# Another place in the round for every step of a three-stage pipeline

## The chip, the cores and the metric

The kernel runs on one core of one Trainium2 chip. The metric is the device time of one launch in microseconds (us), the median over several launches.

## The reference

An input x of 32 sequences, each of 256 tokens by 128 features, goes through four sublayers. Each ends with a residual sum and a layer norm. In short:

```python
x1 = norm(x  + mamba(x))       # in-projection, conv of 4 taps, silu; selective scan over 256 steps, 16 states; out-projection
x2 = norm(x1 + moe(x1))        # router weights; 8 experts: silu(x1@Wg) * (x1@Wu) @ Wd, weighted sum
x3 = norm(x2 + attention(x2))  # linear attention with a decay of 0.9 a step and a denominator
x4 = norm(x3 + mlp(x3) + peer(x3))
# peer: 4 heads find the best 8 of 128x128 key pairs, weight 8 of 2048 experts each with
#       silu(x3 . down) * softmax(scores), and sum up their rows of "up"
```

All of it is float32 and the output is x4 for the 32 sequences. No sequence depends on another.

## The kernel before, in words

The work on one sequence is cut in three stages. **mixer** makes x1, **middle** makes x2 and x3, and **picks** makes x4. Each stage is cut in steps, and a step has the same name on all engines. Time is organised in rounds of `ROUND = 48` slots. In round i the stage picks works on sequence i, while middle and mixer work on later ones. `LEAD` says by how many slots a stage is ahead: at a slot, a stage is at place (slot + lead) mod 48 of sequence i + (slot + lead) div 48. Each step has a place, written as a constant (`CONV = 2`, or a tuple with one place for each of its repetitions, as `SCAN` for its eight).

Slots are no times. `weave` runs on each engine when the program is built. It goes through the slots and lets each stage issue the instructions of this slot, so the places only give the order of the instructions of each engine. `PE_ORDER`, `ACT_ORDER` and `DVE_ORDER` say which stage goes first within a slot (GpSimd follows `DVE_ORDER`). At run time each engine goes through its list in order, and waits on semaphores for what an instruction needs. On VectorE the pieces of the stages of one slot alternate, at each `yield`.

Single buffers tie the engines together. The mixer has two banks of PSUM (`b_ps`, `c_ps`), the middle has `mid[0]`, `mid[1]` and `mid_acc`, and picks has `pick_ps[0]`, `pick_ps[1]` and `pick_sum`. A stage starts on a sequence when it is through with the sequence before, or nearly so. The steps that the prediction names:

- Mixer. The input is turned (`x_in turn`, L791) and copied; `CONV` is 8 matmuls; `xs`, `z` are two silu activations; `PROJ` and `DT` are matmuls; a chain of ScalarE makes softplus (`dt_sum` to `dt_soft`, L659 to L668, with a table load); VectorE makes `delta` and `du` (L1038, L1041); TensorE turns du; ScalarE makes 16 `dA` (L678, step `DECAYS`). Then for each pair c of the 16 states: `FEED` (4 activations `dBu_t`, L634), `TURN` (4 transposes), `SCAN` (one scan of VectorE, L1049), `STATE_C` (GpSimd: a product L561 and, from c = 1, a sum L567). At the end `y_sum` (L572), `MIX_OUT` (matmuls), statistics (L1026 to L1031), four small operations of GpSimd (L577 to L582) and `MIX_NORM` (L622).
- Middle. x1 turned, `LOGITS`, `DISTANCES`, `FALLOFF` and `WEIGHTS` (small operations), then for each expert e: `EXPERT_IN` (2 matmuls), `EXPERT_ACT` (silu, L705), `EXPERT_MUL` (two products, L1129), `EXPERT_TURN` (2 transposes and a copy to `e_h`), `EXPERT_OUT` (2 matmuls). Then `MOE_VAR`, `MOE_NORM`, `X2_TURN`, `QKV`, `SCORES`, `PROBS` (L1138), `ATTEND`, `ATTN_VAR`, `ATTN_NORM`.
- Picks. x3 turned, `SIM` (4 matmuls with copies), `KEYS_TOP` (MAX8, L1166) and `KEYS_NAME` (FIND_INDEX8, L1177), `PAIRS` (L1186 to L1204), `NAME_EXPERTS` (L1213 to L1256), `TO_SLOTS` (L1263 to L1286), `DOTS` (8 times 2 matmuls and a silu, L745), `MLP_IN` and `MLP_MUL` (L749, L1351), `HOT` (L1299) and `PICKED` (L1314, L1317) for each half of the tokens, then eight times `SPREAD` (16 matmuls into `pick_ps`) and `COEF` (a product, L1329), `SUM_START`, eight times `SUM_EXPERTS` (4 matmuls), `PICKS_VAR` and `PICKS_NORM`.

`SPREAD` n waits for the product `MLP_MUL` n + 2 where n is 0 or 1, and else for `COEF` n - 2. Expert e + 2 waits for `e_h` of expert e. SyncE issues, for each mixer sequence, the fetch of the next x (once x_in is turned), the save and the spreading of c, and the store of x4.

Of the kernel before, what the change touches and what calls it, by code (L numbers as in the profile page):

```python
# [39 lines left out]


ROUND = 48
LEAD = dict(picks=0, middle=65, mixer=128)
FIRST_ROUND = (LEAD["mixer"] + ROUND - 1) // ROUND
PE_ORDER = ("mixer", "picks", "middle")
ACT_ORDER = ("middle", "mixer", "picks")
DVE_ORDER = ("mixer", "middle", "picks")

CONV = 2
PROJ = 3  # L50
DT = 3
DELTA = 6
DECAYS = 11
SCAN = (18, 19, 23, 28, 30, 34, 35, 37)
TURN = (16, 19, 22, 26, 28, 33, 35, 36)
STATE_C = (15, 18, 26, 28, 28, 33, 36, 38)
FEED = (11, 13, 16, 18, 22, 26, 33, 33)
MIX_OUT = 39
MIX_VAR = 40
MIX_NORM = 47  # L60

LOGITS = 1
DISTANCES = 3
FALLOFF = 2
WEIGHTS = 3
EXPERT_IN = (4, 4, 9, 10, 13, 15, 19, 24)
EXPERT_ACT = (4, 4, 9, 9, 14, 15, 20, 26)
EXPERT_MUL = (4, 4, 8, 10, 16, 18, 21, 26)
EXPERT_TURN = (8, 8, 11, 12, 18, 20, 27, 30)
EXPERT_OUT = (11, 11, 20, 22, 26, 27, 31, 31)  # L70
MOE_VAR = 31
MOE_NORM = 34
X2_TURN = 38
QKV = 43
SCORES = 44
PROBS = 42
ATTEND = 44
ATTN_VAR = 44
ATTN_NORM = 47

SIM = (2, 3, 4, 4)
KEYS_TOP = (5, 5)
KEYS_NAME = (5, 6)
PAIRS = 6
NAME_EXPERTS = 11
TO_SLOTS = 14
DOTS = (5, 6, 6, 6, 6, 6, 6, 9)
MLP_IN = (7, 13, 16, 18)
MLP_MUL = (11, 14, 15, 17)
HOT = (14, 23)  # L90
PICKED = (15, 26)
SPREAD = (20, 20, 23, 23, 31, 32, 32, 32)
COEF = (21, 21, 23, 26, 29, 29, 30, 34)
SUM_START = (27, 34)
SUM_EXPERTS = (29, 29, 29, 31, 35, 35, 38, 38)
PICKS_VAR = 39
PICKS_NORM = 43

E_RING = 4
RING = 4  # L100
# [54 lines left out]
def weave(steps, i, NB=None):  # L155
# [3 lines left out]
    for slot in range(ROUND):  # L159
        begun = []  # L160
        for stage in steps:
            ahead, place = divmod(slot + LEAD[stage], ROUND)
            if NB is None or 0 <= i + ahead < NB:
# [21 lines left out]
def build(nc, d, out):  # L185
    NB = d["x"].shape[0]
    with ExitStack() as ctx:
# [350 lines left out]
        def _(pool):  # L538
# [10 lines left out]
            def mixer(b, slot):  # L549
                for c in due(STATE_C, slot):  # L550
                    pool.wait_ge(scanned.sem, scanned.at(b, c + 1))
# [12 lines left out]
                    if c > 0:  # L564
                        pool.wait_ge(c_used.sem, c_used.at(b, c + 1))
                        pool.wait_ge(pair_added.sem, pair_added.at(b, c - 1))
                        pool.tensor_tensor(y_pair[:], y_pair[:], product, ALU.add).then_inc(pair_added.sem, 1)  # L567
                if slot == STATE_C[-1]:
                    pool.wait_ge(pair_added.sem, pair_added.at(b))
# [3 lines left out]
                        .then_inc(y_summed.sem, 1)  # L573
                if slot == MIX_VAR:
                    _, mean_var, var_eps, minus_mean, rstd, shift = norm_a
# [30 lines left out]

            steps = {stage: dict(mixer=mixer, middle=middle, picks=picks)[stage] for stage in DVE_ORDER}
            weave(steps, -FIRST_ROUND, NB)
# [5 lines left out]
        def _(act):  # L614
# [23 lines left out]
            def mixer(b, slot):  # L638
                act_a.at(b)
                if slot == 0:  # L640
                    act.wait_ge(x_transposed.sem, x_transposed.at(b))
                    copy(x_t[:, 1:T + 1], b_ps[:, 0:T]).then_inc(x_t_ready.sem, 1)
                if slot == CONV:
                    act.wait_ge(conv_done.sem, conv_done.at(b))
                    for half, dst in ((0, xs), (1, z)):
                        act.activation(dst[:], c_ps[:, half * T:(half + 1) * T], ACT.Silu,
                                       bias=conv_b[:, half:half + 1]).then_inc(xz_ready.sem, 1)
                if slot == PROJ:
                    act.wait_ge(proj_done.sem, proj_done.at(b))
# [5 lines left out]
                    copy(x_dbl[0:RANK + 2 * STATES], b_ps[0:RANK + 2 * STATES, T:2 * T]).then_inc(x_dbl_ready.sem, 1)  # L655
                if slot == DT:

# [11 lines left out]
                    act_a.end()  # L669
                if slot == DECAYS:  # L670
                    act.wait_ge(delta_ready.sem, delta_ready.at(b))

                    act.wait_ge(scanned.sem, scanned.at(b, 0))
                    for n in range(STATES):
                        if n == 3:
# [3 lines left out]
                            .then_inc(dA_ready.sem, 1)  # L679
                for c in due(FEED, slot):  # L680
                    scan_input(b, c)

                if slot == MIX_NORM:
                    act.wait_ge(mix_rstd.sem, mix_rstd.at(b))
# [86 lines left out]
            act.wait_ge(consts_vec.sem, consts_vec.at(0))  # L771
            steps = {stage: dict(mixer=mixer, middle=middle, picks=picks)[stage] for stage in ACT_ORDER}
            weave(steps, -FIRST_ROUND, NB)
# [10 lines left out]
        def _(pe):  # L784
# [14 lines left out]
            def mixer(b, slot):  # L799
                if slot == 0:  # L800
# [3 lines left out]
                    to_columns(b_ps, x_in).then_inc(x_transposed.sem, 1)  # L804
                if slot == CONV:
                    pe.wait_ge(x_t_ready.sem, x_t_ready.at(b))
# [6 lines left out]
                    last.then_inc(conv_done.sem, 1)  # L813
                if slot == PROJ:
                    pe.wait_ge(xz_ready.sem, xz_ready.at(b))
# [3 lines left out]
                    mm(b_ps[0:RANK + 2 * STATES, T:2 * T], w_dbl[:], xs[:]).then_inc(proj_done.sem, 1)  # L819
                if slot == DT:  # L820
                    pe.wait_ge(b_tok_ready.sem, b_tok_ready.at(b))
                    pe.wait_ge(x_dbl_ready.sem, x_dbl_ready.at(b))
                    mm(c_ps[:, 0:T], w_dt[0:RANK], x_dbl[0:RANK]).then_inc(dt_done.sem, 1)
                if slot == DECAYS:
                    pe.wait_ge(du_ready.sem, du_ready.at(b))

                    to_columns(b_ps, du[:].rearrange("p (h n) -> p h n", h=H)).then_inc(du_turned.sem, 1)
                for c in due(TURN, slot):
                    if c == 0:
# [8 lines left out]
                    turn_input(c).then_inc(b_ready.sem, 1)  # L838
                if slot == MIX_OUT:

# [10 lines left out]
            def middle(b, slot):  # L851
# [5 lines left out]
                if slot == LOGITS:  # L857
# [3 lines left out]
                    last.then_inc(logits_done.sem, 1)  # L861
                for e in due(EXPERT_IN, slot):
                    if e == 0:
# [9 lines left out]
                    last.then_inc(gu_done.sem, 1)  # L873
                for e in due(EXPERT_TURN, slot):
                    pe.wait_ge(e_w_ready.sem, e_w_ready.at(b, e + 1))
# [123 lines left out]
            pe.wait_ge(consts_pool.sem, consts_pool.at(0))  # L999
            steps = {stage: dict(mixer=mixer, middle=middle, picks=picks)[stage] for stage in PE_ORDER}  # L1000
            weave(steps, -FIRST_ROUND, NB)
# [15 lines left out]
        def _(vec):  # L1017
# [15 lines left out]
            def mixer(b, slot):  # L1033
                own = vec_a
                own.at(b)
                if slot == DELTA:
                    vec.wait_ge(dt_log_ready.sem, dt_log_ready.at(b))
# [3 lines left out]
                    vec.tensor_tensor(du[:], delta[:], xs[:], ALU.mult).then_inc(du_ready.sem, 1)  # L1041
                for c in due(SCAN, slot):

# [7 lines left out]
                    yield  # L1051
                if slot == MIX_VAR:
                    own.begin()
# [4 lines left out]
            def middle(b, slot):  # L1058
                own = vec_b
                own.at(b)  # L1060
                if slot == DISTANCES:
                    own.begin()
# [12 lines left out]
                        .then_inc(dist_ready.sem, 1)  # L1075
                if slot == WEIGHTS:
                    vec.wait_ge(fall_ready.sem, fall_ready.at(b))
# [377 lines left out]
```

## Time and profile before

| | |
|---|---|
| median of 3 launches | 2219.83 us (2219.22 to 2221.12) |
| the profiled launch | 2221.2 us, of which the span of its instructions 2219.1 us |
| TensorE, matmuls | 1931.5 us busy, 87% |
| VectorE | 1803.9 us, 81% |
| ScalarE | 1399.1 us, 63% |
| GpSimd | 795.5 us, 36% |
| mean granted TensorE clock | 0.959 of full speed |

The span is 32 sequences in a pipeline, with a start in which only the mixer has work and an end in which only picks has. Busy time of matmuls is modelled at their ends, so that consecutive ones overlap in the profile; the time that a step holds its engine is better read from its start to the start of the next.

### The profile page before, as it was taken

What the parts mean: (1) busy time and instruction counts of PE and PEld (TensorE: products, weight loads), DVE (VectorE), ACT (ScalarE), POOL (GpSimd) and SP (SyncE); (2) the same over time, 40 slices, a digit from 0 to 9 for tenths busy, and PEclk for the clock granted to TensorE, in tenths of its full rate; (3) what the DMA queues carried; (4) which work ended last, traced back from release to release, by engine and by line L of the source; (5) the groups of instructions that cost most, each with busy time, mean ns of one, the idle gap of its engine ahead of it and who ended that gap; (6) DMA issues with size and microseconds to landing.
All of it is one profiled execution on the core that took longest, in us unless ns stands there. A gap on an engine that the chain in (4) does not pass through costs nothing.

```text
span 2219.1 us, 43190 instructions
## 1 busy us (share of the span) xinstructions
PE 1931.5 (87%) x14768; PEld 1614.7 (73%) x14768; DVE 1803.9 (81%) x5975; ACT 1399.1 (63%) x3622; POOL 795.5 (36%) x1036
## 2 busy tenths in 40 slices
PE   4568899988889998888999888899988889998886
PEld 2457777777777777777787777778777777777664
DVE  4338888888888888888888888888888888888876
ACT  4556666666666666666666666667666666766332
POOL 3332444332344433234443323444432344442200
PEclk7679999999999999999999999999999999999998
DMA  6111100111110011111001111101111110111000
GB/s 189 41 41 42 44 20 30 42 44 42 44 44 15 35 42 44 42 44 44 11 37 44 44 42 44 44 6 41 44 44 42 44 44 6 41 44 42 1 3 5
DMA packets 33366, 86.87 MB, mean 39 GB/s; under 512 B 4150, under 2 KB 27772, under 8 KB 28796
## 3 DMA queue, kind: packets, MB, share of 16 engines
q1 hardware_dynamic: 32352, 83.91, 10.2%
q8 instruction: 117, 1.92, 0.4%
q14 instruction: 101, 0.83, 0.1%
q10 hardware_dynamic: 796, 0.22, 0.0%
HBM read 79.40 MB, written 4.72 MB: 38 GB/s over the span
## 4 chain that ended last, share of the span: by engine, by line
PE 43%; POOL 15%; ACT 14%; issue 13%; DVE 13%; POOLq 0%; DVEq 0%; ACTq 0%
PE pick_sum L786 12%; POOL y_pair L567 10%; PE pick L786 8%; PE mid L786 7%; PE c_ps L786 7%; PE b_ps L786 4%; DVE hot_lo L1299 3%; POOL state_c L561 2%; PE b_ps L791 2%; DVE dots L1329 2%; PE mid_acc L786 2%; ACT L663 2%; DVE hot_hi L1299 2%; ACT L749 2%; ACT L752 2%
## 5 line engine op out<-in xcount | busy, mean ns | idle before, releaser
L561 POOL TENSOR_TENSOR state_c<-state,c_all 128x512 f32<-128x512 f32 x224 | 285.1, 1273 | 143.0 <-DVE state L1049 143.0
L634 ACT ACTIVATE dBu_t<-du_t,b_tok 128x128 f32<-128x128 f32 x1024 | 318.2, 391 | 1.7 <-DVE hi_names L1402 1.4
L589 POOL TENSOR_TENSOR minus_mean_middle<-zero,mean_var_middle 128x2 f32<-128x2 f32 x64 | 12.5, 195 | 804.2 <-DVE mean_var_middle L1031 804.2
L567 POOL TENSOR_TENSOR y_pair<-y_pair,state_c 128x512 f32<-128x512 f32 x224 | 284.8, 1271 | 17.6
L786 PE MATMUL mid<-moe_gu,x_t 128*128 128x256 f32 x1024 | 254.2, 387 | 5.1 <-ACT e_h L616 3.8
L786 PE MATMUL pick_sum<-w_up,dots 128*128 128x128 f32 x2048 | 252.0, 276 | 2.4 <-DVE dots L1329 2.4
L786 PE MATMUL pick<-x_t,w_down 128*128 128x256 f32 x1024 | 245.7, 388 | 0.0
L786 PEld LDWEIGHTS pick_sum<-w_up,dots 128*128 128x128 f32 x2048 | 238.7, 192 | 2.9 <-DVE dots L1329 2.9
L786 PEld LDWEIGHTS mid<-moe_gu,x_t 128*128 128x128 f32 x1024 | 189.0, 192 | 48.4 <-ACT e_h L616 22.1
L786 PEld LDWEIGHTS pick<-x_t,w_down 128*128 128x128 f32 x1024 | 178.8, 189 | 60.9 <-ACT sim L616 21.0
L1329 DVE TENSOR_TENSOR dots<-pick,dots 128x512 f32<-128x512 f32 x256 | 169.8, 682 | 64.4 <-PE pick L786 63.8
L745 ACT ACTIVATE dots<-pick 128x512 f32<-128x512 f32 x256 | 153.0, 598 | 97.8 <-PE pick L786 97.8
L1049 DVE TENSOR_TENSOR_SCAN state<-dA,b_ps 128x512 f32<-128x512 f32 x128 | 155.7, 1217 | 71.9 <-issue 53.8
L1129 DVE SCALAR_TENSOR_TENSOR e_w<-e_silu,w_tok,mid 128x128 f32<-128x128 f32 x512 | 149.0, 338 | 51.3 <-ACT e_silu L705 50.3
L786 PE MATMUL pick<-pick,hot_lo 128*128 128x64 f16 x4096 | 158.1, 197 | 30.8 <-DVE pick L1317 16.8
L786 PEld LDWEIGHTS pick<-pick,hot_lo 128*128 128x128 f16 x4096 | 143.4, 101 | 56.8 <-DVE pick L1317 26.1
L678 ACT ACTIVATE dA<-delta 128x255 f32<-128x255 f32 x512 | 163.5, 419 | 1.1 <-DVE delta L1038 1.1
L786 PE MATMUL mid_acc<-moe_d,e_h 128*128 128x128 f32 x1024 | 154.0, 278 | 10.5 <-ACT e_h L616 10.5
L1049 DVE TENSOR_TENSOR_SCAN state<-dA,c_ps 128x512 f32<-128x512 f32 x128 | 155.7, 1217 | 7.4 <-issue 7.3
L705 ACT ACTIVATE e_silu<-mid 128x256 f32<-128x256 f32 x256 | 94.5, 382 | 96.0 <-PE mid L786 95.7
L786 PEld LDWEIGHTS mid_acc<-moe_d,e_h 128*128 128x128 f32 x1024 | 136.8, 191 | 19.8 <-ACT e_h L616 16.6
L1299 DVE TENSOR_TENSOR hot_lo<-lo_names,lo 128x4096 f16<-128x4096 f16 x64 | 146.3, 2285 | 0.0
(214 smaller groups left out, 4237.0 us busy)
## 6 DMA issues: line engine op xcount, KB each, us to landing
c_all<-c_dram SPq DMA_DIRECT2D x32, 2048.0 KB, 7.4
x_in<-in_x SPq DMA_DIRECT2D x32, 128.0 KB, 2.1
out<-x SPq DMA_DIRECT2D x32, 128.0 KB, 1.8
w_down<-in_down_t SPq DMA_DIRECT2D x1, 1024.0 KB, 7.2
hot_lo<-in_expert_lo SPq DMA_DIRECT2D x1, 1024.0 KB, 7.6
moe_gu<-in_moe_Wg SPq DMA_DIRECT2D x1, 512.0 KB, 4.5
moe_gu<-in_moe_Wu SPq DMA_DIRECT2D x1, 512.0 KB, 5.9
moe_d<-in_moe_Wd SPq DMA_DIRECT2D x1, 512.0 KB, 7.0
```

Source lines behind the costliest of these rows:

```text
L561: pool.tensor_tensor(product, state[:, c % RING], c_all[:, 2 * c:2 * c + 2].rearrange("p n t -> p (n t)"), ALU.mult)\
L567: pool.tensor_tensor(y_pair[:], y_pair[:], product, ALU.add).then_inc(pair_added.sem, 1)
L634: last = act.activation(dBu_t[:, c % 2, n, h], du_t[:, h], ACT.Copy, scale=b_tok[:, h, 2 * c + n:2 * c + n + 1])
L663: act.preload_act_table_set("natural_log_exp_and_others")
L678: act.activation(dA[:, n, 1:T], delta[:, 1:T], ACT.Exp, scale=-float(n + 1))\
L705: act.activation(e_silu[:, e % 2], mid_tiles[e % 2][:, :, 0], ACT.Silu).then_inc(e_silu_ready.sem, 1)
L745: act.activation(dots[:, 2 * c:2 * c + 2], pick_ps[c % 2][:].rearrange("p (a t) -> p a t", a=2), ACT.Silu).then_inc(dots_ready.sem, 1)
L786: return pe.matmul(dst, lhs, rhs, start=start, stop=stop)
L1049: vec.tensor_tensor_scan(state[:, c % RING], dA[:, 2 * c:2 * c + 2].rearrange("p n t -> p (n t)"), scan_ps[c % 2][:], 0.0, ALU.mult, ALU.a ...
L1129: last = vec.scalar_tensor_tensor(e_w[:, e % 2, h], e_silu[:, e % 2, h], w_tok[:, h, e:e + 1], mid_tiles[e % 2][:, h, 1], ALU.mult, ALU.mult)
L1299: vec.tensor_tensor(hot[:].rearrange("p g (n e) -> p g n e", e=2), names[:].rearrange("p (n e) -> p n e", e=2).unsqueeze(1).broadcast_to(m ...
L1329: vec.tensor_tensor(part, cells, part, ALU.mult).then_inc(coef_ready.sem, 1)
```

## The change

Only constants are changed: the leads of middle and mixer, the order of the stages within a slot on the engines, and the place of nearly all steps. No instruction is added or removed, and no buffer, semaphore or wait is another.

```diff
 ROUND = 48
-LEAD = dict(picks=0, middle=65, mixer=128)
+LEAD = dict(picks=0, middle=59, mixer=127)
-PE_ORDER = ("mixer", "picks", "middle")
-ACT_ORDER = ("middle", "mixer", "picks")
-DVE_ORDER = ("mixer", "middle", "picks")
+PE_ORDER = ("mixer", "middle", "picks")
+ACT_ORDER = ("mixer", "middle", "picks")
+DVE_ORDER = ("picks", "mixer", "middle")
-CONV = 2
-PROJ = 3
-DT = 3
-DELTA = 6
-DECAYS = 11
-SCAN = (18, 19, 23, 28, 30, 34, 35, 37)
-TURN = (16, 19, 22, 26, 28, 33, 35, 36)
-STATE_C = (15, 18, 26, 28, 28, 33, 36, 38)
-FEED = (11, 13, 16, 18, 22, 26, 33, 33)
-MIX_OUT = 39
-MIX_VAR = 40
-MIX_NORM = 47
+PE_ORDER = ("mixer", "middle", "picks")
+ACT_ORDER = ("mixer", "middle", "picks")
+DVE_ORDER = ("picks", "mixer", "middle")
+
+CONV = 5
+PROJ = 6
+DT = 7
+DELTA = 15
+DECAYS = 13
+SCAN = (20, 21, 22, 30, 32, 33, 36, 40)
+TURN = (18, 19, 21, 28, 28, 31, 33, 37)
+STATE_C = (20, 26, 28, 35, 35, 39, 39, 42)
+FEED = (15, 16, 17, 21, 27, 27, 31, 32)
+MIX_OUT = 45
+MIX_VAR = 45
+MIX_NORM = 46
-DISTANCES = 3
+DISTANCES = 4
-WEIGHTS = 3
-EXPERT_IN = (4, 4, 9, 10, 13, 15, 19, 24)
-EXPERT_ACT = (4, 4, 9, 9, 14, 15, 20, 26)
-EXPERT_MUL = (4, 4, 8, 10, 16, 18, 21, 26)
-EXPERT_TURN = (8, 8, 11, 12, 18, 20, 27, 30)
-EXPERT_OUT = (11, 11, 20, 22, 26, 27, 31, 31)
-MOE_VAR = 31
-MOE_NORM = 34
-X2_TURN = 38
-QKV = 43
-SCORES = 44
-PROBS = 42
-ATTEND = 44
-ATTN_VAR = 44
-ATTN_NORM = 47
-
-SIM = (2, 3, 4, 4)
-KEYS_TOP = (5, 5)
-KEYS_NAME = (5, 6)
-PAIRS = 6
-NAME_EXPERTS = 11
-TO_SLOTS = 14
-DOTS = (5, 6, 6, 6, 6, 6, 6, 9)
-MLP_IN = (7, 13, 16, 18)
-MLP_MUL = (11, 14, 15, 17)
-HOT = (14, 23)
-PICKED = (15, 26)
-SPREAD = (20, 20, 23, 23, 31, 32, 32, 32)
-COEF = (21, 21, 23, 26, 29, 29, 30, 34)
-SUM_START = (27, 34)
-SUM_EXPERTS = (29, 29, 29, 31, 35, 35, 38, 38)
-PICKS_VAR = 39
-PICKS_NORM = 43
+WEIGHTS = 4
+EXPERT_IN = (3, 3, 12, 16, 17, 23, 24, 31)
+EXPERT_ACT = (4, 9, 12, 14, 18, 25, 25, 29)
+EXPERT_MUL = (9, 10, 15, 20, 20, 27, 27, 38)
+EXPERT_TURN = (8, 11, 16, 20, 22, 26, 33, 33)
+EXPERT_OUT = (10, 14, 20, 22, 29, 32, 35, 35)
+MOE_VAR = 40
+MOE_NORM = 37
+X2_TURN = 37
+QKV = 39
+SCORES = 42
+PROBS = 45
+ATTEND = 43
+ATTN_VAR = 46
+ATTN_NORM = 45
+
+SIM = (2, 2, 2, 2)
+KEYS_TOP = (6, 11)
+KEYS_NAME = (6, 13)
+PAIRS = 13
+NAME_EXPERTS = 16
+TO_SLOTS = 19
+DOTS = (5, 7, 7, 8, 11, 14, 14, 15)
+MLP_IN = (15, 20, 22, 23)
+MLP_MUL = (18, 25, 30, 31)
+HOT = (28, 33)
+PICKED = (28, 34)
+SPREAD = (25, 25, 25, 26, 33, 35, 38, 38)
+COEF = (32, 32, 32, 32, 37, 39, 39, 41)
+SUM_START = (28, 37)
+SUM_EXPERTS = (30, 31, 32, 34, 42, 43, 43, 43)
+PICKS_VAR = 45
+PICKS_NORM = 47
```

## Rows read from the trace of the kernel before

**Rows 1.** The page: busy time of the engines.

```profile
PE 1931.5 (87%) x14768; PEld 1614.7 (73%) x14768; DVE 1803.9 (81%) x5975; ACT 1399.1 (63%) x3622; POOL 795.5 (36%) x1036
```

**Rows 2.** Timeline of SyncE, fetches of x, the last 25 rounds after the first: start, duration.

```profile
321.62 0.38 SPq L512 DMA_DIRECT2D x_in<-in_x  x1
...
1034.03 0.38 SPq L512 DMA_DIRECT2D x_in<-in_x  x1
...
1099.72 0.38 SPq L512 DMA_DIRECT2D x_in<-in_x  x1
...
1164.01 0.38 SPq L512 DMA_DIRECT2D x_in<-in_x  x1
...
1228.57 0.38 SPq L512 DMA_DIRECT2D x_in<-in_x  x1
...
1942.22 0.38 SPq L512 DMA_DIRECT2D x_in<-in_x  x1
```

**Rows 3.** Window of one round: window, length, busy PE PEld DVE ACT POOL, clock, DMA.

```profile
1098.55:1162.84 64.29, 59.35 (x461) 50.44 (x461) 56.27 (x188) 43.60 (x114) 24.86 (x32) 0.97 0.10 38
```

**Rows 4.** Timeline of TensorE, a full stretch, then a stop.

```profile
1025.98 1.03 PE L786 MATMUL mid<-moe_gu,x_t 128*128 128x256 f32 x4
1026.85 1.03 PE L786 MATMUL pick<-x_t,w_down 128*128 128x256 f32 x4
1027.71 0.61 PE L786 MATMUL mid_acc<-moe_d,e_h 128*128 128x128 f32 x4
1028.15 0.38 PE L791 MATMUL mid<-ident,e_w 128*128 128x128 f32 x2
...
1033.34 0.66 PE L791 MATMUL b_ps<-ident,x_in 128*128 128x128 f32 x2 [1.77 <-ACT x L622]
```

**Rows 5.** Timeline of VectorE in one round, its waits: start, duration, [idle <-releaser].

```profile
1003.79 0.61 DVE L1129 SCALAR_TENSOR_TENSOR e_w<-e_silu,w_tok,mid 128x128 f32<-128x128 f32 x2 [1.10 <-ACT e_silu L705]
...
1043.77 1.29 DVE L1329 TENSOR_TENSOR dots<-pick,dots 128x512 f32<-128x512 f32 x2 [1.82 <-PE pick L786]
...
1046.70 0.43 DVE L1038 TENSOR_TENSOR delta<-dt_pos,dt_soft 128x256 f32<-128x256 f32 x1 [1.64 <-ACT dt_soft L668]
```

**Rows 6.** Timeline of ScalarE: the softplus chain, dA and the first dBu_t.

```profile
1043.12 0.47 ACT L659 ACTIVATE dt_sum<-c_ps,inv_dt 128x256 f32<-128x256 f32 x1 [0.85 <-PE c_ps L786]
...
1046.25 0.42 ACT L668 ACTIVATE dt_soft<-dt_soft 128x256 f32<-128x256 f32 x1
...
1049.77 1.03 ACT L678 ACTIVATE dA<-delta 128x255 f32<-128x255 f32 x3
...
1054.92 2.44 ACT L634 ACTIVATE dBu_t<-du_t,b_tok 128x128 f32<-128x128 f32 x8
```

**Rows 7.** Timeline of VectorE, from the first HOT to MLP_MUL 3.

```profile
1035.59 1.22 DVE L1299 TENSOR_TENSOR hot_hi<-hi_names,hi 128x2048 f16<-128x2048 f16 x1
...
1041.53 0.41 DVE L1351 TENSOR_TENSOR m_h<-m_silu,pick 128x256 f32<-128x256 f32 x1
```

**Rows 8.** Timeline of GpSimd, from the picks norm to y_sum (six products and sums between).

```profile
1005.27 0.19 POOL L600 TENSOR_TENSOR minus_mean_picks<-zero,mean_var_picks 128x2 f32<-128x2 f32 x1 [2.03 <-DVE mean_var_picks L1031]
...
1022.23 0.73 POOL L572 TENSOR_TENSOR y_sum<-y_pair 128x256 f32<-128x256 f32 x1
```

**Rows 9.** Windows in which the clock fell: TensorE at half speed.

```profile
1034.00:1037.00 3.00, 3.00 (x9) 2.37 (x9) 2.86 (x9) 1.47 (x4) 0.77 (x2) 0.55 0.18 49
1109.00:1112.00 3.00, 3.00 (x45) 2.91 (x43) 2.10 (x5) 2.15 (x5) 0.00 (x0) 0.53 1.10 426
```

**Rows 10.** The page, DMA issues: KB each, median us to landing.

```profile
c_all<-c_dram SPq DMA_DIRECT2D x32, 2048.0 KB, 7.4
```

**Rows 11.** The tile shift_mixer on GpSimd, duration ns min/median/max.

```profile
L582 POOL TENSOR_TENSOR shift_mixer<-minus_mean_mixer,rstd_mixer x32: 194/524/529, 66.3 to 2068.0; 128x2 f32<-128x2 f32 x32
```

**Rows 12.** Timeline of GpSimd, one shift_mixer.

```profile
1095.42 0.53 POOL L582 TENSOR_TENSOR shift_mixer<-minus_mean_mixer,rstd_mixer 128x2 f32<-128x2 f32 x1
```

**Rows 13.** Timeline of VectorE at the same time.

```profile
1095.20 0.69 DVE L1222 TENSOR_TENSOR rank_hot<-iota,rank 128x1024 f16<-128x1024 f16 x1
```

## Prediction

> **What bounds the kernel now.** I read the page first, then the granted clock, then the fetches of SyncE (which give the length of a round), then the waits and the timelines of the four engines through one round. The page says that no engine is full: TensorE 87%, VectorE 81% [rows 1]. From one fetch of x to the next is one round. The 25 rounds between the two fetches shown take 1942.22 - 321.62 = 1620.6 us, 64.8 us each [rows 2]. In a round TensorE is busy for 59.4 us by its modelled ends, VectorE for 56.3 us [rows 3]. TensorE's real hold is less. The two matmuls of an EXPERT_IN hold it from one start to the next for 0.87 us, those of an EXPERT_OUT 0.44 [rows 4]. With each step of the round counted so (DOTS, SIM and MLP_IN as EXPERT_IN, CONV as four of them, SUM_EXPERTS as two EXPERT_OUT, a turn as half of one), I reach 55 us at full clock. So TensorE stands still or at half clock for nearly 10 us of a round. VectorE, counted start to start, holds about 57.3 us: HOT and PICKED 2 x 5.61, MAX8 and FIND_INDEX8 2 x 3.8, PAIRS and NAME_EXPERTS 3.8 each, TO_SLOTS 2.0, scans 8 x 1.14, EXPERT_MUL 8 x 0.53, COEF 8 x 0.60, MLP_MUL 4 x 0.33, DISTANCES and WEIGHTS 3.9, ATTN_VAR 1.8, PROBS 0.5, delta and du 0.8, the other statistics 2.4. So it waits for 7.5 us. The largest waits are a COEF for a SPREAD (1.82), delta for softplus (1.64) and a product for its silu (1.10), 4.6 us together [rows 5]. So the kernel is bound by its order: each engine in turn waits in its list for a step that another has behind something else. The floor of any order is VectorE's 57.3 us.
>
> **The change, part by part.** It removes and adds nothing; every instruction costs what it did. What counts is the sum of the waits in the new lists. I wrote out the list of each engine from the constants and walked one full round, with holds from start to start, and the first start of a step put at the latest of: its engine free, each input ended plus the lag that the rows show (0.02 to 0.14 us). Time 0 is the start of the product MLP_MUL 2 on VectorE.
>
> Stretch one, 0 to 8.3. VectorE issues MLP_MUL 2 and 3, free at 0.66. TensorE has been standing since -1.3 and starts SPREAD 0 when the first product ends (0.45), and it ends at 1.08; COEF 0 starts at 1.10: a wait of 0.44. The softplus chain holds ScalarE for 1046.25 + 0.42 - 1043.12 = 3.55 us [rows 6] from -1.80, so delta starts at 1.78: a wait of 0.08, where it was 1.64. COEF 1, du, COEF 2, COEF 3 end the stretch at 4.26. HOT takes 1.14 + 2.20 more, to 7.60 (HOT, PICKED and one product hold VectorE for 1041.53 - 1035.59 = 5.94 us, of which the product is 0.33 [rows 7]). Meanwhile the x2 norm comes behind the softplus chain on ScalarE: x2 turned at 2.64, QKV from 3.56, SUM_START 0, du turned, SUM_EXPERTS 0, and SCORES ends at 8.30. PROBS waits 0.72.
>
> Stretch two, 8.3 to 23.3. PROBS, PICKED 1 and ATTN_VAR run through to 12.89, COEF 4 to 13.49. On ScalarE q, k, v end at 6.33; dA and du_t hold 1054.92 - 49.77 - 1000 = 5.15 us, then each dBu_t 1.22 [rows 6], so turn 0 ends at 13.49: just in time for scan 0. Scan 1 waits 0.13, scan 2 0.06. After COEF 7 and DISTANCES the weights wait 0.36 for FALLOFF. TensorE ends the last SUM_EXPERTS at 23.23, and the statistics of picks wait 0.09. Before, there were three waits of 1.0 to 1.8 us in these steps.
>
> Stretch three, 23.3 to 45.1. GpSimd gets the mean and variance at 24.2. In the list after it stand the norm of picks, then products 2 to 7 and y_sum, as before, and these took 1022.23 + 0.73 - 1005.27 = 17.69 us [rows 8]. So y_sum ends at 41.9. TensorE reaches MIX_OUT at 42.7, with its own waits on the way (SIM 2 0.3, EXPERT_OUT 3 0.3) and 0.8 us to spare over GpSimd. MIX_OUT ends at 44.96. VectorE waits 1.19 for silu 2 (ScalarE has the x4 norm, two dBu_t and copies ahead of it), and then runs scan 5 and 6, all of MAX8 and FIND_INDEX8, scan 7 and two experts, and comes to the statistics of the mixer at 45.07. Here three engines arrive within 0.9 us of one another.
>
> Stretch four, 45.1 to the end. The norm of the mixer takes GpSimd 1.7 us and ScalarE 0.8; x_in is turned at 48.7; CONV waits for nothing but the copy behind the softmax activation's table load, starts at 51.6 and is through at 55.1; PROJ, MLP_IN 3 and DT follow to 58.8, the last EXPERT_OUT to 59.6. In this stretch TensorE stood for 1.77 us before [rows 4], now for some 0.7. VectorE has NAME_EXPERTS, TO_SLOTS, HOT 0, PICKED 0 (5.61 us by [rows 7]) and the middle's statistics in a row, with one wait of 0.3 us for a silu, and is back at MLP_MUL 2 at 60.7.
>
> The waits of VectorE are 0.44 + 0.08 + 0.72 + 0.13 + 0.06 + 0.36 + 0.09 + 1.19 + 0.3, with small change 3.4 us; with its 57.3 us that is 60.7 us at full clock, which is the walk's own end.
>
> The clock. In the three rounds after 1034 TensorE fell twice from its full to its half clock (2.4 and 1.2 GHz), 0.55 and 0.53 in the 3 us windows [rows 9], after it had stood 1.77 us the first time [rows 4]. These rounds last 65.7 us with the fall at their start, on CONV; 64.3 with it at SPREAD; 64.6 without one [rows 2]. So a fall on the path costs 1.3 us, and one elsewhere nothing. In the new order TensorE stands longest (1.8 us) right before SPREAD 0, and what follows, up to SCORES, is on the path. A fall there stretches SPREAD and QKV by up to 1.5 us. At one round in two that is 0.7 us; bounds are 0 and 1.5. I take 61.4 us.
>
> The moved DMAs stay hidden: x_dbl is made at -2.8 and the spread c is first read at 14.8. Its transfer takes 7.4 us [rows 10], which leaves 10 us for the small save ahead of it on SyncE's queue. The fetch of x and the store have most of a round, as they had.
>
> The sum. Some 29.5 rounds' worth of the span runs at the steady length (25 of [rows 2], two before them, the last mixer round, and about half of what the rest of start and end would give). 29.5 x (64.8 - 61.4) = 100 us. From the profiled launch's 2221.2 us (span 2219.1) that leaves 2121; the median of the runs shown lies 1.4 us lower, so 2120.
>
> **The rivals.**
> 1. VectorE and GpSimd in each other's way. GpSimd's shift_mixer, on 2 numbers a partition, takes 194 ns at least and 524 at the median [rows 11]. The one shown starts while VectorE is in rank_hot, a product of two inputs in SBUF, and ends 0.06 us after it [rows 12, 13]: it stood behind it. Before, the two operations of PAIRS that add `top` to `top` began after y_sum. In the walk they come at 41.25, while y_sum (0.73 us [rows 8]) runs from 41.2 to 41.9. If they stand behind it, VectorE loses 0.65 us on the path; the round is 62.05 us and the time 2120 + 29.5 x 0.65 = 2139 (2125 to 2155). Against it: 0.7 us of shift in either list, and they miss each other. The Trainium skill, SBUF — State Buffer, section "Who interferes with whom", says that a VectorE instruction with two SBUF inputs contends with a GpSimd instruction that reads SBUF, and the later one is blocked until the first is through. By that rule this case comes about wherever the two overlap; the row of shift_mixer agrees with it.
> 2. Waits that the walk misses. The three engines meet at MIX_OUT with 0.8 us of slack, and nowhere is there more than 1 or 2. A lag of 0.1 us more on some fifteen to thirty handovers gives rounds of 62.2 to 64.3 us: 2145 to 2205. For it: 55 us of TensorE in 61 leave little air. Against it: each lag is from the rows.
> 3. Slower than before, by the clock. TensorE now has several short stops around SPREAD 0 to 3. If it falls to the half clock more than once a round, each fall costs 1.3 to 1.5 us, since nothing has slack. It decides from three falls a round (60.7 + 3 x 1.4 = 64.9); with four the round is 66.3 us, and the time 2220 + 29.5 x 1.5 = 2264. For it: a stop of 1.8 us is left, as long as the one before a fall in [rows 4]. Against it: TensorE stands for less in all, and there was less than one fall a round.
> 4. No change: GpSimd's chain behind the statistics of picks (17.69 us [rows 8]) sets the round. It would need to start 4.9 us later than in my walk (the 0.8 of slack and the 4.1 of gain), by a wait in SUM_EXPERTS, whose last four now stand in one block. Then 2215 to 2224.
> 5. Better than the walk: hardly a fall of the clock, and holds a little shorter, 60.5 us or less: under 2095.
>
> **How the numbers follow.** The walk with its clock term (60.5 to 62.2 us, 2095 to 2145) 0.41; the port 0.20; waits missed 0.20; slower by the clock 0.10; no change 0.04; better 0.05. The likeliest gives 2120. The range reaches to all but the better case, no change, the slower one and the edge of the missed waits: 2092 to 2200. Within 0.2% (4.4 us, about what a measurement can tell from no change) 0.04, slower 0.10, faster 0.41 + 0.20 + 0.20 + 0.05 = 0.86.
>
> **What the profile of the changed kernel would show.** Fetches 61.4 us apart. VectorE at 85% or more of the span; TensorE with its longest stop before SPREAD 0, and none of 1.77 us before x_in. Delta without a wait; the longest wait of VectorE that of silu 2, some 1.2 us, then PROBS 0.7. y_sum ending just before MIX_OUT. A pair operation of 1 us beside y_sum shows the port. I am wrong if GpSimd's chain starts late, if MIX_OUT or a turn waits for more than 1 us, or if half-clock windows come more than once a round.

## The result, and the profile after

The changed kernel takes 2115.52 us (median of 4 launches, 2112.91 to 2116.56); the kernel before, on the same chip, 2220.47 us. The ratio is 0.9525, with a 95% interval of 0.9509 to 0.9542: 4.75% faster. The forecast was 2120 us, in a range of 2092 to 2200.

The page of the changed kernel, first the busy time of the engines over the span of 2114.4 us:

```profile
span 2114.4 us, 43190 instructions
...
PE 1896.4 (90%) x14768; PEld 1616.6 (76%) x14768; DVE 1808.1 (86%) x5975; ACT 1374.5 (65%) x3622; POOL 791.2 (37%) x1036
```

The instructions are the same in number, and VectorE's busy time is what it was [rows 1]. Only its share has risen, from 81 to 86%, since the span is shorter. TensorE's modelled busy time is 35 us less. What makes up these 35 us is not shown; the mean granted clock is nearly the same, 0.962 where it was 0.959.

SyncE's timeline gives the rounds. The same fetches as in [rows 2]:

```profile
309.67 0.38 SPq L512 DMA_DIRECT2D x_in<-in_x  x1
...
1045.99 0.38 SPq L512 DMA_DIRECT2D x_in<-in_x  x1
...
1107.20 0.38 SPq L512 DMA_DIRECT2D x_in<-in_x  x1
...
1289.59 0.38 SPq L512 DMA_DIRECT2D x_in<-in_x  x1
...
1351.82 0.38 SPq L512 DMA_DIRECT2D x_in<-in_x  x1
...
1842.50 0.38 SPq L512 DMA_DIRECT2D x_in<-in_x  x1
```

25 rounds take 1842.50 - 309.67 = 1532.8 us, 61.31 us each, where it was 64.82. Sixteen of them last 60.7 to 61.2 us (60.82 on average) and nine 62.1 to 62.25, as the one from 1289.59. So 25 x 3.51 = 88 us of the gain are made in these rounds, 12 us before the first of them (309.67 against 321.62), and 5 us after the last (2114.4 - 1842.50 = 271.9 against 2219.1 - 1942.22 = 276.9).

VectorE's timeline of one round, only its waits and what stands around GpSimd's y_sum (the second number is the duration, the bracket the wait before it):

```profile
1005.03 0.56 DVE L1138 TENSOR_TENSOR probs<-mid_acc,decay 128x384 f32<-128x384 f32 x1 [0.37 <-PE mid_acc L786]
...
1016.11 0.17 DVE L1070 TENSOR_SCALAR off_center<-inh 128x16 f32<-128x16 f32 x1
...
1016.89 0.18 DVE L1078 SCALAR_TENSOR_TENSOR zone_w<-inh,near 128x16 f32<-128x16 f32 x1 [0.39 <-ACT fall L700]
...
1019.93 0.49 DVE L1026 BATCH_NORM_STATS2 stats_picks<-pick_sum 128x6 f32<-128x128 f32 x2 [0.35 <-PE pick_sum L786]
...
1026.40 0.61 DVE L1129 SCALAR_TENSOR_TENSOR e_w<-e_silu,w_tok,mid 128x128 f32<-128x128 f32 x2 [0.98 <-ACT e_silu L705]
...
1037.93 0.74 DVE L1186 TENSOR_TENSOR pair<-top 128x256 f32<-128x256 f32 x2
1038.71 0.68 DVE L1192 CAST key<-top_i 128x128 f16<-128x128 uint32 x1
...
1057.61 0.72 DVE L1351 TENSOR_TENSOR m_h<-m_silu,pick 128x256 f32<-128x256 f32 x2
1058.88 0.69 DVE L1329 TENSOR_TENSOR dots<-pick,dots 128x512 f32<-128x512 f32 x1 [0.55 <-PE pick L786]
1059.49 0.41 DVE L1038 TENSOR_TENSOR delta<-dt_pos,dt_soft 128x256 f32<-128x256 f32 x1
```

Against [rows 5]: delta no longer waits, and the longest wait left is the one for silu 2, 0.98 us. The prediction's time 0 is 1057.61 here.

The first COEF waits 0.55 us, and [rows 5] has 1.82 for it, but that row is of a round that begins at the half clock. Such were eight of the 25 rounds before. In the other seventeen this COEF waited 0.48 to 0.53 us, so nothing was gained there. What stood in round after round before, and is gone now, is delta's wait (0.78 to 1.65 us, 1.38 on average), that of a later COEF, and those of the scans. VectorE before, in a round without a fall at its start:

```profile
978.46 1.29 DVE L1329 TENSOR_TENSOR dots<-pick,dots 128x512 f32<-128x512 f32 x2 [0.48 <-PE pick L786]
...
992.30 1.29 DVE L1329 TENSOR_TENSOR dots<-pick,dots 128x512 f32<-128x512 f32 x2 [1.00 <-PE pick L786]
...
1007.38 1.22 DVE L1049 TENSOR_TENSOR_SCAN state<-dA,b_ps 128x512 f32<-128x512 f32 x1 [0.57 <-issue]
...
1012.34 1.22 DVE L1049 TENSOR_TENSOR_SCAN state<-dA,b_ps 128x512 f32<-128x512 f32 x1 [1.13 <-issue]
```

All bracketed waits of VectorE together were 7.0 us a round on average over the 25 rounds. They are 3.2 us now, and 2.65 in a round such as the one above.

GpSimd in the round of the changed kernel shown above, from the statistics of picks to y_sum (the chain of [rows 8]):

```profile
1020.90 0.19 POOL L600 TENSOR_TENSOR minus_mean_picks<-zero,mean_var_picks 128x2 f32<-128x2 f32 x1 [5.36 <-DVE mean_var_picks L1031]
...
1037.86 1.40 POOL L572 TENSOR_TENSOR y_sum<-y_pair 128x256 f32<-128x256 f32 x1
```

And TensorE, at MIX_OUT and at the stop ahead of SPREAD 0 (what was 1.77 us ahead of x_in in [rows 4] is gone):

```profile
1039.37 0.44 PE L786 MATMUL b_ps<-w_out,y_sum 128*128 128x128 f32 x2
...
1045.58 0.38 PE L791 MATMUL b_ps<-ident,x_in 128*128 128x128 f32 x2
...
1055.61 1.16 PE L786 MATMUL mid_acc<-moe_d,e_h 128*128 128x128 f32 x8
1058.15 1.09 PE L786 MATMUL pick<-pick,hot_lo 128*128 128x64 f16 x32 [1.38 <-DVE m_h L1351]
```

A window of one of the nine long rounds, where the clock fell: its granted clock is 0.55, right behind that stop, on SPREAD and QKV (compare [rows 9]). Below it a window at the same place of a round of 60.85 us. SPREAD 0 waited the same 1.38 us there, and the clock stayed at 1.00.

```profile
1303.00:1306.00 3.00, 2.77 (x36) 2.62 (x37) 2.41 (x6) 0.98 (x3) 0.00 (x0) 0.55 0.94 388
```

```profile
1180.07 1.09 PE L786 MATMUL pick<-pick,hot_lo 128*128 128x64 f16 x32 [1.38 <-DVE m_h L1351]
```

```profile
1181.00:1184.00 3.00, 2.57 (x45) 2.11 (x42) 3.00 (x7) 1.30 (x4) 0.08 (x1) 1.00 1.01 426
```

### The profile page after: what moved, and what is told of

Same layout as the page of the kernel before. It is cut to its first block, busy times and chain, and to the rows that moved or that the text cites. A ratio compares the mean times of both kernels' runs of the same rounds, so it can differ in the third digit from the quotient of the medians.

```text
span 2114.4 us, 43190 instructions
## 1 busy us (share of the span) xinstructions
PE 1896.4 (90%) x14768; PEld 1616.6 (76%) x14768; DVE 1808.1 (86%) x5975; ACT 1374.5 (65%) x3622; POOL 791.2 (37%) x1036
## 4 chain that ended last, share of the span: by engine, by line
PE 62%; DVE 26%; issue 5%; ACT 2%; POOL 1%; DVEq 0%; POOLq 0%; ACTq 0%
PE pick L786 19%; PE pick_sum L786 11%; PE mid L786 10%; PE mid_acc L786 7%; PE c_ps L786 6%; DVE top_i L1177 4%; PE mid L791 3%; PE b_ps L791 3%; DVE e_w L1129 3%; DVE top L1166 2%; DVE pair_i L1204 2%; DVE pick L1314 2%; PE c_ps L791 2%; DVE pick L1317 2%; DVE score L1195 2%
## 5 line engine op out<-in xcount | busy, mean ns | idle before, releaser
L786 PE MATMUL mid<-moe_gu,x_t 128*128 128x256 f32 x1024 | 259.8, 387 | 0.1
L786 PE MATMUL pick_sum<-w_up,dots 128*128 128x128 f32 x2048 | 257.2, 276 | 1.8 <-DVE dots L1329 1.8
L786 PE MATMUL pick<-x_t,w_down 128*128 128x256 f32 x1024 | 251.5, 384 | 0.0
L786 PEld LDWEIGHTS pick_sum<-w_up,dots 128*128 128x128 f32 x2048 | 243.5, 192 | 3.6 <-DVE dots L1329 2.1
L786 PE MATMUL mid_acc<-moe_d,e_h 128*128 128x128 f32 x1024 | 158.9, 283 | 2.4
```

What stands on the lines that cost most here:

```text
L786: return pe.matmul(dst, lhs, rhs, start=start, stop=stop)
```

## The experiments

The theory is that of the prediction: the round is the work of VectorE and the few waits in its new list, with a term for the clock. The main rivals are that TensorE, 90% busy, is the bound, that waits simply add up, and that the port which VectorE and GpSimd share takes more than a walk by start times can see. All times below are medians beside runs of the kernel before on the same chip. "Mean round" is over the 25 rounds between the seventh and the last fetch of the profiled launch; for the changed kernel it is 61.31 us. A "fall" is a stretch in which the granted clock of TensorE is at its half level. Each of the changed kernel's nine long rounds has one, behind SPREAD 0, and the sixteen others have none. For the other kernels too the rounds with a fall are told apart from those without.

**The cast of PAIRS later.**

```diff
-                vec.tensor_copy(key_16[:], top_i[:].rearrange("p h c i -> p i (h c)")).then_inc(own.sem, own.step())
                 for h in range(H):
                     for c in range(HEADS):
                         vec.max(score[:, h, c], pair[:, h, c]).then_inc(own.sem, own.step())
+                vec.tensor_copy(key_16[:], top_i[:].rearrange("p h c i -> p i (h c)")).then_inc(own.sem, own.step())
```

> The changed kernel with one conversion of VectorE (the cast of top_i to key_16 in PAIRS) moved behind the eight MAX8 after it. In the changed kernel's trace that cast took 0.68 us beside y_sum on GpSimd, and 0.27 us before the change: 0.4 us lost on VectorE, which my walk has as the engine on the path from there to the next round. Walk: the round is 0.4 us shorter (61.3 to 60.9 us), 29.5 rounds give -12 us, about 2104 us. Rival, TensorE's full list bounds the round (90% busy): no gain, 2115 us.

Measured: 2111.97 us, ratio 0.9504 (0.9491 to 0.9517). Mean round 61.16 us, the shortest 60.29. That is a third of what I expected, and the intervals of the two kernels overlap. The traces show why it is less. In most rounds of the changed kernel y_sum and the first `pair` operation start within 0.1 us of each other, and it differs from round to round which of them is held up: y_sum takes 1.40 us in nine of the 25 rounds, the two `pair` operations 1.26 or 1.27 in thirteen, and 0.94 to 0.99 in the other three. In the round shown above y_sum took 1.40 us (0.73 alone) and the cast then 0.68 (0.28 alone). In the next round of the same launch, GpSimd and then VectorE:

```profile
1098.57 0.73 POOL L572 TENSOR_TENSOR y_sum<-y_pair 128x256 f32<-128x256 f32 x1
```

```profile
1098.65 1.27 DVE L1186 TENSOR_TENSOR pair<-top 128x256 f32<-128x256 f32 x2
1099.95 0.28 DVE L1192 CAST key<-top_i 128x128 f16<-128x128 uint32 x1
```

Here `pair` stood, for 0.53 us. VectorE loses 0.4 us by the one and 0.5 by the other outcome. Moving the cast helps only in rounds of the first kind, of which the kernel with the cast later has six in 25. Such a round of it looks like this on GpSimd and VectorE, and the next fetches are 60.29 us apart:

```profile
486.37 1.39 POOL L572 TENSOR_TENSOR y_sum<-y_pair 128x256 f32<-128x256 f32 x1
```

```profile
486.44 0.74 DVE L1186 TENSOR_TENSOR pair<-top 128x256 f32<-128x256 f32 x2
```

```profile
494.08 0.38 SPq L512 DMA_DIRECT2D x_in<-in_x  x1
...
554.37 0.38 SPq L512 DMA_DIRECT2D x_in<-in_x  x1
```

60.29 against 60.82 us in the rounds where `pair` took 1.26: what VectorE is spared there, the round is shorter by. So VectorE's list is the path at this place, and the port takes part in each round.

**Pair 2 on GpSimd earlier.**

```diff
-STATE_C = (20, 26, 28, 35, 35, 39, 39, 42)
+STATE_C = (20, 26, 27, 35, 35, 39, 39, 42)
```

> The changed kernel with STATE_C of pair 2 one slot earlier, so that GpSimd does the product and the sum of pair 2 ahead of the norm of picks, in the 5.4 us in which it stood there. Its chain behind the norm is then 2.6 us shorter and y_sum ends before PAIRS. Walk without the shared port: as with the cast moved, -12 us (2104). Rival, that is the port: product and sum now run beside the small operations of WEIGHTS, several of which have two inputs in SBUF; some of them stand behind GpSimd by up to 1.27 us each, the round gets 0.5 to 2 us longer, +3 to +45 us net (2118 to 2160). If GpSimd's chain had set the round, its 2.6 us would come back in full: 2038 us.

Measured: 2149.67 us, ratio 0.9680 (0.9666 to 0.9693): 34 us slower than the changed kernel, though GpSimd's chain behind the norm of picks is shorter by one pair and y_sum is away from PAIRS. Mean round 62.55, shortest 61.69 us. VectorE's timeline, beside the product and the sum of pair 2:

```profile
1030.60 1.16 DVE L1064 TENSOR_SCALAR r_exp<-r_exp 128x16 f32<-128x16 f32 x1
...
1032.08 1.03 DVE L1070 TENSOR_SCALAR off_center<-inh 128x16 f32<-128x16 f32 x1
```

and GpSimd's at that time:

```profile
1030.46 1.27 POOL L561 TENSOR_TENSOR state_c<-state,c_all 128x512 f32<-128x512 f32 x1
1031.81 1.27 POOL L567 TENSOR_TENSOR y_pair<-y_pair,state_c 128x512 f32<-128x512 f32 x1
```

Two operations on 16 numbers a partition, 0.17 us each when alone, start 0.14 and 0.27 us behind a GpSimd operation and end with it. That is 1.85 us of VectorE lost. It is the port, as the rival said, but on other instructions than I had named: these have one input in SBUF. The round without a fall, 61.7 us, is only 0.9 to 1.0 us longer than before this edit, for two things are spared: `pair` and the cast are not held up any more (0.74 and 0.28 us), and the statistics of picks do not wait for TensorE (0.35 us in the changed kernel). The rest of the mean round's 1.24 us is the clock, with fifteen falls in the 25 rounds where there were nine. That GpSimd's chain sets the round is refuted.

**The stop of TensorE filled.**

```diff
                 for n in due(SPREAD, slot):
+                    if n == 0:
+                        pe.wait_ge(x4_ready.sem, x4_ready.at(b, 0))
+                        for _ in range(3):
+                            mm(pick_sum[:, 0:T], mlp_g[:, 0:P], x3_t[:])
                     spread(b, n)
```

> The changed kernel with three idle matmuls of 256 columns (1.3 us in all, into a bank that is free there, no result used) in front of SPREAD 0, where TensorE stood 1.4 us. In the changed kernel's trace 8 of 27 rounds last 62.1 to 62.25 us in place of 60.8, with the half clock right behind this stop. Walk: the stop makes the clock fall; without it all rounds last 60.8, -1.3 x 9 = -12 us (about 2104). Rival, the fall comes from elsewhere or by itself: the same share of long rounds, 2115 us; and if the idle matmuls hold up SPREAD 0, up to +4 us.

Measured: 2102.7 us, ratio 0.9462 (0.9450 to 0.9475): 13 us faster than the changed kernel by doing more work. Mean round 60.95 us, and none of the 25 above 61.5. TensorE at that place:

```profile
1052.52 1.16 PE L786 MATMUL mid_acc<-moe_d,e_h 128*128 128x128 f32 x8
1053.51 1.46 PE L786 MATMUL pick_sum<-x_t,mlp_g 128*128 128x256 f32 x6
1055.05 1.09 PE L786 MATMUL pick<-pick,hot_lo 128*128 128x64 f16 x32
```

The stop is gone, and with it every fall in the 25 rounds; the clock's mean rises from 0.962 to 0.970. So the nine long rounds are the clock's, and they needed the stop of 1.4 us. The stop alone does not make a fall, since it stood in the other sixteen rounds too. Six rounds of this kernel last 61.45 us without a fall, for a reason that I did not follow.

**The longest wait of VectorE removed.**

```diff
-FEED = (15, 16, 17, 21, 27, 27, 31, 32)
+FEED = (15, 16, 17, 21, 27, 27, 31, 33)
```

> The changed kernel with FEED of pair 7 one slot later, so that on ScalarE the silu of expert 2 comes ahead of it. It was the longest wait of VectorE, 0.98 us in each round. If each wait of the busiest engine adds to the round, as my prediction added them up: -0.98 x 29.5 = -29 us (2086). A walk through the steps behind it says no gain: VectorE gets ahead by 1 us, then waits for the copies of SIM and for turn 7, both of which come 0.1 us later: 2112 to 2118 us.

Measured: 2113.48 us, ratio 0.9523 (0.9510 to 0.9536), mean round 61.24. No gain, as the walk through the next steps says. The wait for silu 2 is gone, and the MAX8 behind it, which did not wait, now waits 0.74 us for ScalarE's copies of SIM:

```profile
1028.05 1.65 DVE L1166 MAX8 top<-sim 128x8 f32<-128x128 f32 x8 [0.74 <-ACT sim L616]
```

So most of the 0.98 us was no loss of the round. Where the other 0.24 went I did not follow.

**One matmul more on TensorE.**

```diff
-                    for h in range(H):
+                    for h in ((0, 0, 1) if e == 6 else range(H)):
                         last = mm(mid[e % 2][:, h * 2 * P:(h + 1) * 2 * P], x1_t[:, h * P:(h + 1) * P],
```

> The changed kernel with one matmul of 256 columns more on TensorE, a repeat within EXPERT_IN 6 just ahead of MIX_OUT (0.43 us a round). Walk: VectorE comes to the mixer's statistics 0.55 us after MIX_OUT has ended, and TensorE stands 0.26 to 0.4 us further on, so the work is absorbed: 2115 us, at most +3. Rival, TensorE (90% busy) is the bound: 0.43 x 30 = +13, 2128 us.

Measured: 2113.98 us, ratio 0.9522 (0.9509 to 0.9535), mean round 61.31. It costs nothing, in rounds without a fall neither (60.82 us in both). TensorE is not the bound at this place.

**Three MAX8 more on VectorE.**

```diff
+                for c in range(3):
+                    vec.max(spare[:, c], sim[:, 1, c]).then_inc(own.sem, own.step())
                 vec.transpose(slot_nt[:].rearrange("p h a g -> p (h a g)"), ...)
```

(Two further lines of the edit, the buffer `spare` and the count `VEC_PICKS`, are left out here, as are the arguments at the end of the last line.)

> The changed kernel with three more MAX8 on VectorE (0.6 us a round, into a buffer that nothing reads) in TO_SLOTS, where my walk has VectorE as the path and only 0.1 us of waiting behind it. Walk: +0.5 x 29.5 = +15, 2130 us. Rival, TensorE is the bound: VectorE's work is absorbed, 2115 us.

Measured: 2119.62 us, ratio 0.9546 (0.9533 to 0.9559), mean round 61.47, shortest 60.84. It costs 0.16 us a round of the 0.6 added, a quarter of what I expected, more than the rival's nothing, and the intervals overlap a little. Part of the rest is in the changed kernel's own trace: VectorE ended the last PICKED operation and came to the middle's statistics at 1056.81, where the last EXPERT_OUT of TensorE ended at 1055.61 + 1.16 = 1056.77. Both arrive together. The walk had TensorE some 0.3 us earlier and took this place for VectorE's alone. The rounds tell more than their mean. The sixteen without a fall last 61.11 us on average, 0.29 longer than the changed kernel's, which is half of what was added. The nine with a fall are no longer than they were (62.11 against 62.19 us): behind a late SPREAD and QKV, PROBS waits some 0.67 us where it waited 1.16, so the added work takes the place of a wait.

**The old order of the stages within a slot, all three.**

```diff
-PE_ORDER = ("mixer", "middle", "picks")
-ACT_ORDER = ("mixer", "middle", "picks")
-DVE_ORDER = ("picks", "mixer", "middle")
+PE_ORDER = ("mixer", "picks", "middle")
+ACT_ORDER = ("middle", "mixer", "picks")
+DVE_ORDER = ("mixer", "middle", "picks")
```

> The changed kernel with PE_ORDER, ACT_ORDER and DVE_ORDER as they were before the change; all places and leads stay new. Walk: on TensorE QKV now comes behind SUM_START 0 (1.14 us) and SCORES behind SUM_EXPERTS 1 (0.89), so PROBS waits some 2 us more; delta comes ahead of COEF 0 and waits for softplus, 0.5 us; GpSimd does pair 2 ahead of the norm of picks and the port costs what it costs in the run with pair 2 earlier, 1 us. +3.5 us a round, +103 us: 2218 us (2170 to 2230). Rival, the order within a slot is a detail and the places carry the gain: 2115 to 2130 us.

Measured: 2390.96 us, ratio 1.0777 (1.0760 to 1.0793). Every place and lead is new, and the kernel is 275 us slower than the changed one and 171 us slower than before. I had the sign, and a third of the size: mean round 70.6 us, shortest 68.56. The rival, that the order within a slot is a detail, is refuted.

**Each order by itself.** Three kernels, each the changed one with one of these lines as before.

> The changed kernel with only PE_ORDER as before (picks ahead of middle within a slot). Walk: QKV 1.14 us later behind SUM_START 0, SCORES 0.89 more behind SUM_EXPERTS 1, PROBS waits 2 us more, r_exp comes behind two SPREADs (0.9), expert turns behind MLP_IN 2 and DOTS: +3.5 us a round, 2215 us (2190 to 2260). It should be the largest of the three orders. Rival: the old order costs through the clock, by falls to the half clock in most rounds, and then the shortest round is no longer than 61.5.

Measured: 2165.43 us, ratio 0.9753 (0.9736 to 0.9771), mean round 62.95, 50 us slower. 100 were expected, and as the largest of the three; it is the smallest. The rival, falls of the clock in most rounds with a shortest round of 61.5 at most, is out too: seven rounds of 25 have a fall, and the shortest lasts 62.11. PROBS waits 1.0 us more, half of the expected:

```profile
966.01 0.56 DVE L1138 TENSOR_TENSOR probs<-mid_acc,decay 128x384 f32<-128x384 f32 x1 [1.39 <-PE mid_acc L786]
```

> The changed kernel with only ACT_ORDER as before (middle ahead of mixer within a slot). Walk: e_h 6 and 7 come ahead of xs and z on ScalarE, and e_h 7 waits for TensorE's turn behind CONV, so xs, PROJ, DT and softplus come 1.1 us later, and with them the norm of x2, QKV and PROBS: +1.0 to 1.5 us a round, 2150 us (2140 to 2165). Rival: ScalarE is busy 65% and absorbs it, 2115 us.

Measured: 2172.92 us, ratio 0.9787 (0.9772 to 0.9802), mean round 63.22, 57 us slower; 35 were expected. PROBS waits no more than it did (0.37 us). The delay shows at three other places, where the changed kernel's VectorE does not wait:

```profile
959.90 0.49 DVE L1026 BATCH_NORM_STATS2 stats_middle<-mid_acc 128x6 f32<-128x128 f32 x2 [0.91 <-PE mid_acc L786]
...
977.90 1.22 DVE L1049 TENSOR_TENSOR_SCAN state<-dA,b_ps 128x512 f32<-128x512 f32 x1 [0.75 <-issue]
...
993.23 1.65 DVE L1166 MAX8 top<-sim 128x8 f32<-128x128 f32 x8 [0.96 <-ACT sim L616]
```

> The changed kernel with only DVE_ORDER as before (mixer, middle, picks; for GpSimd too). Walk: delta waits 0.5 us for softplus ahead of COEF 0 in place of behind it, and GpSimd does pair 2 ahead of the norm of picks, which alone cost 1.2 us a round by the port: +1.7 us a round, 2165 us (2150 to 2180). Rival: only GpSimd's change counts, 2150 us.

Measured: 2172.32 us, ratio 0.9780 (0.9765 to 0.9795), mean round 63.23, 57 us slower; 50 were expected. In a round without a fall delta waits again, PROBS hardly more than in the changed kernel (0.47 against 0.37 us), and the small operations stand behind GpSimd (0.16 and 0.18 us when alone):

```profile
1023.79 0.43 DVE L1038 TENSOR_TENSOR delta<-dt_pos,dt_soft 128x256 f32<-128x256 f32 x1 [0.96 <-ACT dt_soft L668]
...
1031.08 0.56 DVE L1138 TENSOR_TENSOR probs<-mid_acc,decay 128x384 f32<-128x384 f32 x1 [0.47 <-PE mid_acc L786]
...
1041.68 0.41 DVE L1064 TENSOR_SCALAR r_exp<-r_exp 128x16 f32<-128x16 f32 x1
...
1043.91 0.78 DVE L1078 SCALAR_TENSOR_TENSOR zone_w<-inh,near 128x16 f32<-128x16 f32 x1 [0.39 <-ACT fall L700]
```

The three cost 50, 57 and 57 us alone, 164 in sum, and 275 together. A part of this is the clock. Over the same 25 rounds, in us:

| kernel | mean round | rounds with a fall | mean of the others | more than the changed kernel's |
|---|---|---|---|---|
| changed | 61.31 | 9 | 60.82 | |
| old TensorE order | 62.95 | 7 | 62.64 | 1.82 |
| old ScalarE order | 63.22 | 2 | 63.11 | 2.29 |
| old VectorE order | 63.23 | 15 | 62.46 | 1.64 |
| all three old | 70.60 | 17, two falls each | 68.56 | 7.74 |

In rounds without a fall the old VectorE order costs what the walk gave (1.7 us expected). The old ScalarE order costs more (1.0 to 1.5 expected), the old TensorE order half (3.5), and all three twice (3.5). The three alone add up to 5.75 us there, and together they cost 7.74. Why they do more together is not shown. The rest of the 275 us is falls: a round of the last kernel with two of them lasts 71.5 us.

**One wait of the kernel before removed alone.**

```diff
-DELTA = 6
+DELTA = 8
```

> The kernel before with DELTA at place 8 in place of 6, so that VectorE does COEF 2 and HOT 1 ahead of delta, for which it waited 1.64 us in each round. It removes one of the largest waits alone. Walk: delta comes at 1049.0 instead of 1046.7 in the round that my prediction shows; du is turned 1.35 us later, SUM_START 0 and SCORES behind it too, and PROBS starts 0.77 us later than it did: +22 us, 2242 us. Rival, waits of VectorE add up, each removed one is a gain: up to -1.64 x 29.5 = -48, 2172 us.

Measured: 2269.85 us, ratio 1.0228 (1.0212 to 1.0244), mean round 66.55: 50 us slower than before, where 22 were expected. Delta waits no more, and PROBS, which did not wait in the kernel before, waits for 2.3 us:

```profile
1004.12 0.42 DVE L1038 TENSOR_TENSOR delta<-dt_pos,dt_soft 128x256 f32<-128x256 f32 x1
1007.30 0.56 DVE L1138 TENSOR_TENSOR probs<-mid_acc,decay 128x384 f32<-128x384 f32 x1 [2.30 <-PE mid_acc L786]
```

The clock has a part in this as well. It falls 22 times in the 25 rounds, where the kernel before had eleven falls. The shortest round is 65.50 us and was 64.27, so some 1.2 us of the 1.7 are there without the clock.

**The stop filled and the cast later.** Both edits shown above.

> The changed kernel with both: the three idle matmuls ahead of SPREAD 0 and the cast of key_16 behind the MAX8. The first alone took the mean round from 61.31 to 60.95 us, the second to 61.16 with a shortest round of 60.29. If the two gains are of different causes (clock, port) they add up: mean round 60.7 to 60.8, some 2098 us. If the cast's gain was no gain but chance (its interval touches the changed kernel's): 2103 us.

Measured: 2097.58 us, ratio 0.9448 (0.9427 to 0.9468), the fastest kernel here; mean round 60.87, the clock 0.974. The median is what the two gains add up to, but its interval includes the filled kernel's ratio, 0.9462, so the part of the cast isn't shown by the time alone. The rounds show it: five of the 25 last 60.30 to 60.33 us, and the filled kernel has none below 60.72.

## Why the prediction was right

**The walk.** It gave 60.7 us at full clock, and the rounds without a fall last 60.7 to 60.85 us, but for one of 61.21. Its places hold where I looked, counted from MLP_MUL 2: statistics of picks at 19.93 + 60.8 - 57.61 = 23.1 (23.3 predicted), y_sum's start within 0.2 us, and MIX_OUT at 1039.37 + 60.8 - 1057.61 = 42.6 (42.7). The 0.8 us that y_sum had to spare there are only 0.1 in the round shown, where it took 1.40 us. The waits it named are there: COEF 0 0.55 (0.44 predicted), PROBS 0.37 (0.72), FALLOFF 0.39 (0.36), picks 0.35 (0.09), silu 2 0.98 (1.19). The small ones at delta, at two scans and at another silu (0.57 us together) are not. So the waits are 2.65 us, where the prediction's sum had 3.4, and all else of the round is 58.2 us where it had 57.3. Both terms were off, in opposite directions; that their total is right is luck in part.

**Two errors that cancelled.** The walk took DISTANCES from the kernel before, where `off_center` took 0.54 us and held VectorE for 0.58, for it ran beside a product of GpSimd. It takes 0.17 us after (the second row of VectorE above) and holds VectorE for 0.21. And the walk left out the port at PAIRS, which costs 0.4 to 0.5 us a round. That the two are of a size is luck. The second is rival 1. It came about, at 0.4 to 0.5 us and not 0.65; the round without it is 60.3 us, as the kernel with the cast moved shows. So the forecast's number was right, but its case ("the walk with its clock term") and rival 1 hold together, and I had kept them apart.

**The clock.** The term of 0.7 us was one fall of 1.3 to 1.5 us in every second round, at SPREAD 0. It was nine rounds in 25, 1.3 to 1.5 us each, which is 0.5 us, at that place; with the stop filled the time fell by 13 us. The kernel before lost nearly as much: eight of its 25 rounds begin with a fall, on CONV, and last 65.7 us, and the others 64.3 to 64.6, which is 0.4 us a round. So the clock has no part in the gain.

**The sum.** 100 us were forecast from 29.5 rounds of 3.4 us, and 105 us were measured in the span. 3.5 us a round were gained in 25 rounds and 17 us at the two ends, where I had counted 4.5 rounds' worth, 15 us.

**The rivals.** Rival 2 (waits missed) did not come about. Rival 3 (slower by the clock) had the mechanism but there was less than one fall a round; in the kernel with all old orders two falls make a round 3 us longer. Rival 4 (GpSimd's chain) is refuted by pair 2 earlier: its chain got 2.6 us shorter and the round longer. What the prediction took from the kernel before by adding waits, that VectorE's waits of 7.5 us shrink to 3.4, is near as a balance (7.0 and 3.2 us are measured, falls included) but not as a list of prices. It named the three largest waits from rows of more than one round, one of them with a fall: the 1.82 us at the COEF stood in a third of the rounds only, and the 1.13 us at a scan was left out. And the wait of 0.98 us in the changed kernel was worth nothing, delta's before (1.38 us on average) less than nothing.

**What stays open.** Why the added work on VectorE costs only half of itself in rounds without a fall, why the old TensorE order cost half and all three orders twice what the walk gave, and what the 0.9 us are by which VectorE's holds exceed the 57.3, beyond the 0.4 to 0.5 at PAIRS. The walks of the experiments assumed that all other engines keep their times; that this is what fails for larger shifts is a guess.

## What to carry to other kernels

When two engines are 80 to 90% busy and only the order changes, write out the lists and walk one steady round with holds from start to start; that gave the time within 0.3% here, two errors of 0.4 us having cancelled. Do not price a single wait by its length: removing the longest one gave nothing, and removing one of 1.4 us in the kernel before cost 2.3%. Look at rounds with and without a fall of the clock apart, since a mean mixes them. A short stop of TensorE can be worth filling with idle matmuls, and small VectorE operations should be kept away from GpSimd's long ones.

## What the runs showed of the hardware

- An operation of VectorE on 16 numbers with a single input in SBUF (TENSOR_SCALAR, 0.17 us alone) took 1.16 and 1.03 us beside GpSimd's product and sum: the port is lost to these too, not only to operations with two SBUF inputs. The Trainium skill, SBUF — State Buffer, section "Who interferes with whom", has this: `tensor_scalar`, copy and cast can enter a mode with two ports. The traces agree for the cast as well (0.68 us beside y_sum, 0.28 alone). I had looked only for two inputs.
- When y_sum and `pair` start within 0.1 us, either may be the one that stands: y_sum took 0.73 or 1.40 us, `pair` 1.27 or 0.74, changing from round to round in one launch (y_sum stood in nine rounds of 25, `pair` in thirteen). The one whose start is recorded first is not always the one that goes ahead: at 1037.86 y_sum started first, and lost.
- A stop of 1.4 us of TensorE was followed by the half clock in nine rounds of 25 (granted clock 0.55 in the window shown) and by none in sixteen (1.00). With three idle matmuls in it (1.46 us in the row shown) there was no fall in 25 rounds.
